# Where a division and its transpose stand between two outer products: two places in a four-run mixture-of-experts kernel

## The chip, the cores and the metric

The kernel runs as one program on the 8 cores of one Trainium2 chip, each core on its own 2 of the 16 sequences. The metric is the device time of the slowest core in microseconds. Before the change the median of three runs is 292.92 us (292.51 to 292.93).

## The reference

The input is 16 sequences of 256 tokens by 128 channels. Six blocks are added to x one after another: a feed-forward, a recurrent mixer with attention, the same feed-forward, a mixture of experts, a gated linear recurrence, and the same mixture of experts again.

```python
x = x + 0.5 * ffn(layernorm(x)); x = x + mixer(layernorm(x)); x = x + 0.5 * ffn(layernorm(x))
x = x + 0.5 * moe(layernorm(x)); x = x + gla(layernorm(x)); x = x + 0.5 * moe(layernorm(x))
# moe, 8 heads of 64, 8 experts: every token picks one expert per head
gates = sigmoid(x @ w_gate); sel = argmax(gates); gm = one_hot(sel) * gates
values = einsum('bhne,ehdk,bnd->bhnk', gm, value_experts, x)
out = einsum('bhij,bhjk->bhik', softmax(causal(q k^T / 8)), values)
out = einsum('bhne,ehkd,bhnk->bhnd', gm, output_experts, out).sum(heads)
# gla, 16 heads of 8: S = exp(gk) * S + k v^T, o = S q, for every token in turn
```

## The kernel before, in words

A core holds its two sequences as two 128-token tiles each. The mixture of experts is passed four times: runs 0 and 1 are the first mixture of sequences 0 and 1, runs 2 and 3 the second mixture of the same two. Each run has something else laid beside it: run 0 the rest of the mixer of sequence 1, run 1 the linear recurrence of sequence 0, run 2 that of sequence 1, run 3 nothing.

There is no planner. Each engine has its own instruction order, written out by hand. A run is a list of points: heads are points 1 to 8, turned heads 9 to 16, weigh 17, the 16 steps of the expert outputs 18 to 33. The work beside it is a generator that yields the point at which its next piece may be issued; `beside.until(p)` issues all pieces whose point is at most p. The points of the linear recurrence are the table GLA_AT (line 63), one list for each engine.

In a run (`moe_tensor`, `moe_scalar`, `moe_vector`; 16 expert products, 16 selections, 8 heads):

- TensorE makes expert product j (three passes, L1117 to L1119) into one of two banks in turn, VectorE copies of it the rows that chose this expert (selection j, L1284, a predicated copy). Expert product j waits until selection j-2 has emptied its bank. Products 0 to 7 stand behind the scores of the heads, 8 to 15 behind the turned heads.
- ScalarE makes the exponentials of each head with their row sums (L1215). TensorE turns the exponentials of head h (three transposes, L1143), ScalarE copies them scaled (L1224); the turning of head h waits for the copy of head h-1.
- The division of the factors is on VectorE: reciprocal of the row sums (L1313) and multiplication by the chosen gate (L1314), when all eight heads have their sums. TensorE turns the 128x16 factors (L1133), ScalarE copies them (L1231), and SyncE stores them to DRAM (L1263) and loads them back spread over 64 rows each (L1269, four loads).
- Weigh (L1156) multiplies the turned exponentials with the selected values. VectorE multiplies the result with the loaded factors (L1322) and then with the masks of the chosen experts (L1330); TensorE multiplies that with the output weights (L1170).

The turn stands behind expert product 8+h for the h that COEFS_AT names for the run, and the division behind selection 8+h-1.

The linear recurrence beside runs 1 and 2 makes its states in four chunks: TensorE spreads the values (L452), VectorE makes the outer product with the keys (L463) and two scans over the tokens (L476). After the second chunk GpSimd multiplies the first half of the states with the queries (L485, 128x1024), after the fourth the second half. TensorE sums these products (L495). The first sums have point 13, the second 16, ahead of weigh. On TensorE the spreads stand at GLA_AT["tensor"][3] to [6], the gate matmuls (L1400) at [7], the sums at [8] and [9]; on VectorE the outer products stand at GLA_AT["vector"][3] to [6].

A wait on one of these engines holds everything behind it on that engine.

Of the kernel before, what the change touches and what calls it, by code (L numbers as in the profile page):

```python
# [59 lines left out]
END = 1000  # L60


GLA_AT = {"tensor": (2.5, 4, 4.5, 6.5, 7, 8, 10, 11, 13, 16, 17, 22, 23), "scalar": (2, 3, 4, 4, 4, 5, 17, 17, 20, 20, 27),
          "pool": (0, 4, 12, 12, 17, 17, 21), "vector": (0, 0.5, 4.5, 7, 8, 10, 12, 20, 22, 25)}


FRONT_STEPS = 15
# [16 lines left out]
def of(i, n=1, per=1):  # L84

    return i * per + n
# [47 lines left out]
def seq(k, n):  # L134
    return k.x[:, n * TILES:(n + 1) * TILES, :]


def flat(ap):
    return ap.rearrange("p t c -> p (t c)")
# [224 lines left out]
def ffn_pool(pool, k, s, j, at=(0, 0)):  # L364
    n = j % B
    yield at[0]
    ln_power(pool, k, s, n, j)
    yield at[1]
    if j == 0:
        pool.wait_ge(k.fold.b_ready, 1)  # L370

    pool.wait_ge(s.norm_ready, j + 1)
    pool.tensor_tensor(seq(k, n), seq(k, n), k.b_ffn[:].unsqueeze(1).broadcast_to([P, TILES, C]), ALU.add).then_inc(s.biased, 1)
# [544 lines left out]
Q_BANKS, K_BANKS, LOGIT_BANKS = E_BANKS, ((4, 2), (6, 5)), (1, 7)  # L918
ORDER = [(t, e) for e in range(NE) for t in range(TILES)]

COEFS_AT = (2, 1, 1, 1)


def moe_stage(nc, k):
# [110 lines left out]
def moe_front_pool(pool, k, s, r, at):  # L1035
    n = r % B
    yield at[0]
    ln_power(pool, k, s, n, r)
    yield at[1]
    pool.wait_ge(s.nT_ready, r + 1)  # L1040
    pool.tensor_tensor(s.n_low[:, n, :], s.nT[:, n, :], s.n_high[:, n, :].bitcast(F32), ALU.subtract).then_inc(s.low_ready, 1)
# [33 lines left out]
def moe_tensor(pe, k, s, r, beside, following):  # L1075
# [29 lines left out]
    def expert_values(j):  # L1105

        t, e = ORDER[j]

        if j == 0:
            pe.wait_ge(s.gate_exp_ready, r + 1)  # L1110
        elif j >= 2:
            pe.wait_ge(s.selected, of(r, j - 1, SEL))
        if r == 0 and t == 0:
            pe.wait_ge(k.experts_split, e + 1)
        high, low = (part[:, n, t * P:(t + 1) * P] for part in (s.n_high, s.n_low))
        out = e_banks[j % 2][:, :]
        pe.matmul(out, high, k.experts_high[:, e, :], start=True, stop=False)  # L1117
        pe.matmul(out, high, k.experts_low[:, e, :], start=False, stop=False)  # L1118
        pe.matmul(out, low, k.experts_high[:, e, :], start=False, stop=True).then_inc(s.experts_ready, 1)  # L1119
# [10 lines left out]
    def turn_coefs():  # L1130

        pe.wait_ge(s.coef_ready, r + 1)
        pe.transpose(s_banks[2][0:TILES * EH, T:T + P], s.coef[:], w["ident"]).then_inc(s.coefs_turned, 1)  # L1133
# [54 lines left out]
    for h in range(EH):  # L1188
        turn_probs(h)
        expert_values(EH + h)  # L1190
        if h == COEFS_AT[r]:
            turn_coefs()
# [11 lines left out]
def moe_scalar(act, k, s, r, beside, following):  # L1204
# [14 lines left out]
    for h in range(EH):  # L1219
# [6 lines left out]
        ins.then_inc(s.probsT_ready, 1)  # L1226
        if h == COEFS_AT[r]:
            act.wait_ge(s.coefs_turned, r + 1)
# [45 lines left out]
def moe_vector(dve, chain, k, s, r, beside, following):  # L1274
    n = r % B
    s_banks, e_banks, acc = [k.bank[b] for b in S_BANKS], [k.bank[b] for b in E_BANKS], k.bank[S_BANKS[2]]

    def select(j):

        t, e = ORDER[j]  # L1280
        dve.wait_ge(s.experts_ready, of(r, j + 1, SEL))
        if j >= TILES:
            dve.wait_ge(s.selected, of(r, j - TILES + 1, SEL))
        dve.copy_predicated(s.values[:, t, :, :], s.onehot[:, t, :, e:e + 1].bitcast(U32).broadcast_to([P, EH, EK]),  # L1284
                            e_banks[j % 2][:, :].rearrange("p (h e) -> p h e", e=EK)).then_inc(s.selected, 1)

    def largest(h):
        if h == 0 and r == 0:
            dve.wait_ge(k.loaded["moe_masks"], 16)
            dve.wait_ge(k.mixer.pv_done, GROUPS)  # L1290
        elif h == 0:
            dve.wait_ge(s.probs_turned, of(r, 0, EH))
        dve.wait_ge(s.rows_ready, of(r, h + 1, EH))
        for t in range(TILES):
            at = slice(t * P, t * T + P)
            ins = dve.tensor_tensor_reduce(s.probs[:, h, at], s_banks[h % 3][:, at], k.w["mask_rows"][:, at], -1.0, -MASKED,  # L1296
                                           ALU.add, ALU.min, s.minus_max[:, h, t:t + 1])
        ins.then_inc(s.max_done, 1)

    beside.until(AT_START)  # L1300
    dve.wait_ge(s.onehot_ready, r + 1)
    for p in range(PAIRS):
        largest(2 * p)
        largest(2 * p + 1)
        beside.until(AT_HEAD + 2 * p - 0.5)
        for h in (2 * p, 2 * p + 1):
            select(h)
            beside.until(AT_HEAD + h)
    for h in range(EH):
        select(EH + h)  # L1310
        if h == COEFS_AT[r] - 1:
            dve.wait_ge(s.exp_done, of(r, EH, EH))
            chain.link(dve.reciprocal(s.coef[:], s.sums[:]))  # L1313
            dve.tensor_tensor(s.coef[:], s.coef[:], s.top_gate[:], ALU.mult).then_inc(s.coef_ready, 1)  # L1314
        beside.until(AT_PROBS + h)
    beside.until(AT_WEIGH)
    for g in range(SPREADS):
        if g in (0, 2):
            b = g // 2
            dve.wait_ge(s.coefs_loaded[b], 32 * (r + 1))  # L1320
            dve.wait_ge(s.o_ready, of(r, b + 1, 2))
            dve.tensor_tensor(s.oT[:, 2 * b:2 * b + 2, :].rearrange("p g t -> p (g t)"), e_banks[b][:, :],  # L1322
                              s.coefs[:, 2 * b:2 * b + 2, :].rearrange("p g t -> p (g t)"), ALU.mult).then_inc(s.oT_ready, 1)
            dve.wait_ge(s.oT_ready, of(r, b + 1, 2))
        if g == 0:
            dve.wait_ge(s.masks_loaded, 16 * EH * (r + 1))
        if of(r, g - 2, SPREADS) > 0:
            dve.wait_ge(s.picked_used, of(r, g - 2, SPREADS))
        p, e = g // (NE // 2), 2 * (g % (NE // 2))
        dve.tensor_tensor(s.picked[g % 3], s.masks[:, p, e:e + 2, :],  # L1330
                          s.oT[:, p, :].unsqueeze(1).broadcast_to([P, 2, T]), ALU.mult).then_inc(s.picked_ready, 1)
        beside.until(AT_OUT + g)
        following.until(AT_OUT + g)
    dve.wait_ge(s.picked_used, of(r, SPREADS, SPREADS))
    dve.scalar_tensor_tensor(flat(seq(k, n)), acc[:, 0:TILES * C], 0.5, flat(seq(k, n)), ALU.mult, ALU.add).then_inc(s.x_done, 1)
# [185 lines left out]
def build(nc, dram, shapes, out):  # L1521
    k = Stage(nc, None, "all")
    with ExitStack() as stack, nc.Block() as block:
# [68 lines left out]
        def _(pe):  # L1592
# [9 lines left out]
            second.base = RUN  # L1602
            others = (lambda: second, lambda: Beside(gla_tensor(pe, k, gla, 0, GLA_AT["tensor"])), lambda: Beside(gla_tensor(pe, k, gla, 1, GLA_AT["tensor"])), lambda: nothing)
            for r in range(MOE_RUNS):
# [7 lines left out]
        def _(act):  # L1612
# [13 lines left out]
            others = (lambda: second,  # L1626
                      lambda: Beside(gla_scalar(act, chain, k, gla, 0, GLA_AT["scalar"])), lambda: Beside(gla_scalar(act, chain, k, gla, 1, GLA_AT["scalar"])),
                      lambda: nothing)
# [8 lines left out]
        def _(pool):  # L1637
# [5 lines left out]
            Beside(ffn_pool(pool, k, ffn, 2), moe_front_pool(pool, k, moe, 0, (0, 0))).until(END)  # L1643
            others = (lambda: Beside(ffn_pool(pool, k, ffn, 3, FFN_AT["pool"]), base=RUN), lambda: Beside(gla_pool(pool, k, gla, 0, GLA_AT["pool"])),
                      lambda: Beside(gla_pool(pool, k, gla, 1, GLA_AT["pool"])), lambda: nothing)
            for r in range(MOE_RUNS):
# [7 lines left out]
        def _(dve):  # L1654
# [14 lines left out]
            for point in range(RUN):  # L1669
# [3 lines left out]
                if point == 1:  # L1673
                    temp_vector(dve, chain, k, f)
                second.until(point)
            second.base = RUN
            others = (lambda: second, lambda: Beside(gla_vector(dve, chain, k, gla, 0, GLA_AT["vector"])), lambda: Beside(gla_vector(dve, chain, k, gla, 1, GLA_AT["vector"])),
                      lambda: nothing)
            for r in range(MOE_RUNS):
                beside = others[r]()  # L1680
                following = (Beside(moe_front_vector(dve, chain, k, moe, r + 1, FRONT_AT["vector"])) if r + 1 < MOE_RUNS
                             else nothing)
                moe_vector(dve, chain, k, moe, r, beside, following)
                beside.until(END)
                following.until(END)
# [80 lines left out]
```

## Time and profile before

| | |
|---|---|
| profiled execution | 292.8 us |
| span of its slowest core | 291.0 us (all cores 288.7 to 291.0) |
| TensorE busy | 262.2 us, 90% of the span |
| VectorE busy | 211.5 us, 73% |
| ScalarE busy | 126.3 us, 43% |
| GpSimd busy | 56.4 us, 19% |
| chain that ended last | TensorE 58%, VectorE 26%, issue 6%, ScalarE 5%, GpSimd 3% |

All rows are of one execution on its slowest core, in microseconds from the first instruction. The chain that ended last is followed back from the last instruction to what released each step, so its shares say which engine held the end, where busy shares do not. The granted clock is the share of TensorE's full 2.4 GHz that it was given; 0.50 is 1.2 GHz.

### The profile page before, as it was taken

What the parts mean: (1) busy time and instruction counts of PE and PEld (TensorE: products, weight loads), DVE (VectorE), ACT (ScalarE), POOL (GpSimd) and SP (SyncE); (2) the same over time, 40 slices, a digit from 0 to 9 for tenths busy, and PEclk for the clock granted to TensorE, in tenths of its full rate; (3) what the DMA queues carried; (4) which work ended last, traced back from release to release, by engine and by line L of the source; (5) the groups of instructions that cost most, each with busy time, mean ns of one, the idle gap of its engine ahead of it and who ended that gap; (6) DMA issues with size and microseconds to landing.
All of it is one profiled execution on the core that took longest, in us unless ns stands there. A gap on an engine that the chain in (4) does not pass through costs nothing.

```text
span 291.0 us, 5164 instructions; the slowest of 8 cores (288.7 to 291.0 us)
## 1 busy us (share of the span) xinstructions
PE 262.2 (90%) x1933; PEld 201.5 (69%) x1933; DVE 211.5 (73%) x522; ACT 126.3 (43%) x360; POOL 56.4 (19%) x55
## 2 busy tenths in 40 slices
PE   8888799998799999999994998999859989999996
PEld 6566586547665557989573777886646788867795
DVE  2658977938377547967889678677996776796773
ACT  2155265832369983021791440327814304277100
POOL 4313006991100000120013222100133121000000
PEclk9899999999799999999996899999968999999999
DMA  6995000000007511000570200006602000065200
GB/s 157 320 329 205 0 2 0 3 0 2 0 0 164 132 34 42 2 0 2 124 171 3 72 0 2 0 0 160 136 3 74 0 0 2 23 160 133 72 2 18
DMA packets 7561, 18.57 MB, mean 64 GB/s; under 512 B 1072, under 2 KB 4592, under 8 KB 7280
## 3 DMA queue, kind: packets, MB, share of 16 engines
q1 hardware_dynamic: 7536, 18.24, 23.3%
q8 instruction: 15, 0.25, 0.3%
q14 instruction: 10, 0.08, 0.1%
HBM read 17.81 MB, written 0.43 MB: 63 GB/s over the span
## 4 chain that ended last, share of the span: by engine, by line
PE 58%; DVE 26%; issue 6%; ACT 5%; POOL 3%; POOLq 0%; ACTq 0%; DVEq 0%
PE bank L1170 15%; PE bank L191 5%; PE bank L1117 5%; DVE all_states L476 4%; PE bank L1119 4%; PE bank L1118 4%; PE bank L809 3%; DVE mixer_vaug L1284 3%; PE bank L1143 3%; PE bank L793 2%; DVE all_turned_place L1330 2%; PE bank L973 2%; PE bank L1156 2%; PE bank L616 2%; DVE mixer_probs L1322 1%
## 5 line engine op out<-in xcount | busy, mean ns | idle before, releaser
L1284 DVE COPY_PREDICATED mixer_vaug<-moe_onehot,bank 128x512 f32<-128x512 uint32 x64 | 45.4, 730 | 18.3 <-PE bank L1119 18.2
L1170 PE MATMUL bank<-all_pack_moe_o,all_turned_place 128*128 128x128 f32 x352 | 44.7, 278 | 1.4 <-DVE all_turned_place L1330 0.9
L1170 PEld LDWEIGHTS bank<-all_pack_moe_o,all_turned_place 128*128 128x128 f32 x352 | 41.5, 192 | 3.4 <-DVE all_turned_place L1330 1.7
L191 PE MATMUL bank<-all_clock_rows 128*128 128x256 bf16 x275 | 38.6, 289 | 1.1 <-POOL all_clock_rows L239 1.1
L1330 DVE TENSOR_TENSOR all_turned_place<-moe_masks,mixer_probs 128x512 f32<-128x512 bf16 x44 | 31.5, 739 | 8.7 <-PE bank L1170 8.3
L1117 PE MATMUL bank<-all_experts_high,moe_n_high 128*128 128x512 f32 x64 | 31.0, 484 | 3.0 <-DVE mixer_vaug L1284 2.9
L191 PEld LDWEIGHTS bank<-all_clock_rows 128*128 128x128 bf16 x275 | 26.9, 103 | 9.6 <-issue 2.9
L1215 ACT ACTIVATE mixer_probs<-mixer_probs,moe_minus_max 128x128 f32<-128x128 f32 x64 | 28.3, 443 | 5.1 <-DVE moe_minus_max L1296 5.0
L1224 ACT ACTIVATE all_turned_place<-bank,moe_top_gate 128x256 f32<-128x256 f32 x64 | 23.4, 417 | 14.5 <-PE bank L1143 14.1
L476 DVE TENSOR_TENSOR_SCAN all_states<-all_decay,all_states 128x256 f32<-128x256 f32 x32 | 26.0, 855 | 0.5
L174 POOL TENSOR_TENSOR all_rstd<-all_var_eps,all_minus_half 128x2 f32<-128x2 f32 x12 | 9.5, 789 | 85.3 <-DVE all_var_eps L169 85.2
L1119 PE MATMUL bank<-all_experts_high,moe_n_low 128*128 128x512 f32 x64 | 25.8, 404 | 0.0
L1118 PE MATMUL bank<-all_low_moe_v,moe_n_high 128*128 128x512 f32 x64 | 25.8, 404 | 0.0
L1170 PE MATMUL bank<-all_pack_moe_o,moe_picked 128*128 128x128 f32 x160 | 21.7, 278 | 0.7 <-DVE moe_picked L1330 0.7
L485 POOL TENSOR_TENSOR all_prod<-all_states,all_qT 128x1024 f32<-128x1024 f32 x6 | 14.2, 2363 | 41.1 <-DVE all_states L476 41.1
L1296 DVE CUSTOM_DVE_ANT_0 mixer_probs<-bank,all_pack_moe_masks 128x128 f32<-128x128 f32 x64 | 19.0, 354 | 3.5 <-PE bank L1102 3.1
L1170 PEld LDWEIGHTS bank<-all_pack_moe_o,moe_picked 128*128 128x128 f32 x160 | 19.5, 192 | 1.2 <-DVE moe_picked L1330 1.2
L1117 PEld LDWEIGHTS bank<-all_experts_high,moe_n_high 128*128 128x128 f32 x64 | 12.6, 198 | 8.9 <-DVE mixer_vaug L1284 6.1
L1143 PE MATMUL bank<-all_pack_ffn,mixer_probs 128*128 128x128 f32 x96 | 17.5, 295 | 0.0
L1143 PEld LDWEIGHTS bank<-all_pack_ffn,mixer_probs 128*128 128x128 f32 x96 | 12.7, 151 | 5.1 <-ACT all_turned_place L1224 2.1
L1330 DVE TENSOR_TENSOR moe_picked<-moe_masks,mixer_probs 128x512 f32<-128x512 bf16 x20 | 13.8, 689 | 2.6 <-PE bank L1170 2.3
L1119 PEld LDWEIGHTS bank<-all_experts_high,moe_n_low 128*128 128x128 f32 x64 | 12.4, 194 | 2.9
(212 smaller groups left out, 444.6 us busy)
## 6 DMA issues: line engine op xcount, KB each, us to landing
moe_masks<-masks_out SPq DMA_DIRECT2D x32, 256.0 KB, 6.1
all_pack_moe_v<-in_moe_v SPq DMA_DIRECT2D x1, 2048.0 KB, 16.9
all_pack_moe_o<-in_moe_o SPq DMA_DIRECT2D x1, 2048.0 KB, 21.7
moe_coefs<-coefs_out SPq DMA_DIRECT2D x16, 128.0 KB, 3.1
all_pack_mix_back<-in_mix_back SPq DMA_DIRECT2D x1, 640.0 KB, 9.4
all_pack_moe_front<-in_moe_front SPq DMA_DIRECT2D x1, 608.0 KB, 11.0
all_pack_mix_front<-in_mix_front SPq DMA_DIRECT2D x1, 581.5 KB, 7.6
all_pack_gla<-in_gla SPq DMA_DIRECT2D x1, 520.5 KB, 22.3
```

What stands on the lines that cost most here:

```text
L191: pe.matmul(k.bank[bank][:, T:2 * T], k.clock_rows[:, 0:P], k.clock_rows[:], start=fresh, stop=True, skip_group_check=True)
L476: dve.tensor_tensor_scan(s.M[:, e, :], s.decay[:, n, :], s.kv[:, e, :], 0.0, ALU.mult, ALU.add).then_inc(s.scan_done, 1)
L1117: pe.matmul(out, high, k.experts_high[:, e, :], start=True, stop=False)
L1118: pe.matmul(out, high, k.experts_low[:, e, :], start=False, stop=False)
L1119: pe.matmul(out, low, k.experts_high[:, e, :], start=False, stop=True).then_inc(s.experts_ready, 1)
L1143: ins = pe.transpose(s_banks[h % 2][:, b * P:(b + 1) * P], s.probs[:, h, b * P:(b + 1) * P], w["ident"])
L1170: ins = pe.matmul(acc[:, t * C:(t + 1) * C], s.picked[g % 3][:, j, t * P:(t + 1) * P], w["moe_o"][:, p, e + j, :], start=(g == 0 and j == ...
L1215: ins = act.activation(s.probs[:, h, at], s.probs[:, h, at], ACT.Exp, scale=-1.0, bias=s.minus_max[:, h, t:t + 1], accum_out=s.sums[:, t * ...
L1224: ins = act.activation(s.probsT[:, h, at], s_banks[h % 2][:, at], ACT.Copy, scale=s.top_gate[:, t * EH + h:t * EH + h + 1])
L1284: dve.copy_predicated(s.values[:, t, :, :], s.onehot[:, t, :, e:e + 1].bitcast(U32).broadcast_to([P, EH, EK]), e_banks[j % 2][:, :].rearra ...
L1296: ins = dve.tensor_tensor_reduce(s.probs[:, h, at], s_banks[h % 3][:, at], k.w["mask_rows"][:, at], -1.0, -MASKED, ALU.add, ALU.min, s.min ...
L1330: dve.tensor_tensor(s.picked[g % 3], s.masks[:, p, e:e + 2, :], s.oT[:, p, :].unsqueeze(1).broadcast_to([P, 2, T]), ALU.mult).then_inc(s.p ...
```

## The change

In runs 1 and 2 the two entries of COEFS_AT become 2, and the division's place is written as that entry less (1, 2, 2, 1): it stays behind selection 8 in runs 1, 2 and 3 and behind selection 9 in run 0. The turn of the factors on TensorE and its copy on ScalarE go behind turned head 2 in runs 1 and 2. In GLA_AT, VectorE's outer product 1 goes from point 8 (behind selection 7) to point 9 (behind selection 8 and the division), TensorE's spread 1 from point 7 to 8 and spread 2 from 8 to 9.

```diff
-GLA_AT = {"tensor": (2.5, 4, 4.5, 6.5, 7, 8, 10, 11, 13, 16, 17, 22, 23), "scalar": (2, 3, 4, 4, 4, 5, 17, 17, 20, 20, 27),
-          "pool": (0, 4, 12, 12, 17, 17, 21), "vector": (0, 0.5, 4.5, 7, 8, 10, 12, 20, 22, 25)}
+GLA_AT = {"tensor": (2.5, 4, 4.5, 6.5, 8, 9, 10, 11, 13, 16, 17, 22, 23), "scalar": (2, 3, 4, 4, 4, 5, 17, 17, 20, 20, 27),
+          "pool": (0, 4, 12, 12, 17, 17, 21), "vector": (0, 0.5, 4.5, 7, 9, 10, 12, 20, 22, 25)}
...
-COEFS_AT = (2, 1, 1, 1)
+COEFS_AT = (2, 2, 2, 1)
...
     for h in range(EH):
         select(EH + h)
-        if h == COEFS_AT[r] - 1:
+        if h == COEFS_AT[r] - (1, 2, 2, 1)[r]:
             dve.wait_ge(s.exp_done, of(r, EH, EH))
             chain.link(dve.reciprocal(s.coef[:], s.sums[:]))
             dve.tensor_tensor(s.coef[:], s.coef[:], s.top_gate[:], ALU.mult).then_inc(s.coef_ready, 1)
```

## Rows read from the trace of the kernel before

**Rows 1.** List of waits, whole span: engine line, releaser: us, times, longest.

```profile
PE bank L1133 <- DVE moe_coef L1314: 6.8, 2, 3.4
```

**Rows 2.** Timeline, VectorE, run 1: start, us, engine, line, operation, tiles, shapes, idle before.

```profile
152.77 0.70 DVE L1284 COPY_PREDICATED mixer_vaug<-moe_onehot,bank 128x512 f32<-128x512 uint32 x1
153.36 0.68 DVE L463 TENSOR_TENSOR all_states<-bank,all_kT 128x512 f32<-128x512 f32 x1
...
155.86 0.24 DVE L1313 RECIPROCAL moe_coef<-moe_sums 128x16 f32<-128x16 f32 x1
156.14 1.67 DVE L1314 TENSOR_TENSOR moe_coef<-moe_coef,moe_top_gate 128x16 f32<-128x16 f32 x1
...
160.63 0.73 DVE L1284 COPY_PREDICATED mixer_vaug<-moe_onehot,bank 128x512 f32<-128x512 uint32 x1 [0.31 <-PE bank L1119]
162.82 0.74 DVE L1284 COPY_PREDICATED mixer_vaug<-moe_onehot,bank 128x512 f32<-128x512 uint32 x1 [1.46 <-PE bank L1119]
163.46 0.67 DVE L463 TENSOR_TENSOR all_states<-bank,all_kT 128x512 f32<-128x512 f32 x1
164.16 1.27 DVE L476 TENSOR_TENSOR_SCAN all_states<-all_decay,all_states 128x256 f32<-128x256 f32 x2
165.35 1.34 DVE L1284 COPY_PREDICATED mixer_vaug<-moe_onehot,bank 128x512 f32<-128x512 uint32 x2
```

**Rows 3.** One tile's instructions, moe_coef: least, median and greatest ns of four.

```profile
L1314 DVE TENSOR_TENSOR moe_coef<-moe_coef,moe_top_gate x4: 174/922/1731, 102.8 to 263.4; 128x16 f32<-128x16 f32 x4
```

**Rows 4.** Timeline, GpSimd: products of the scanned states, mixer and run 1.

```profile
26.76 2.35 POOL L485 TENSOR_TENSOR all_prod<-all_states,all_qT 128x1024 f32<-128x1024 f32 x1 [8.94 <-DVE all_states L476]
...
155.43 2.34 POOL L485 TENSOR_TENSOR all_prod<-all_states,all_qT 128x1024 f32<-128x1024 f32 x1 [6.80 <-DVE all_states L476]
165.52 2.39 POOL L485 TENSOR_TENSOR all_prod<-all_states,all_qT 128x1024 f32<-128x1024 f32 x1 [7.75 <-DVE all_states L476]
```

**Rows 5.** Timeline, TensorE, run 1: expert product 9, its last pass, the turn.

```profile
153.53 0.50 PE L1117 MATMUL bank<-all_experts_high,moe_n_high 128*128 128x512 f32 x1 [1.20 <-DVE mixer_vaug L1284]
...
154.09 0.39 PE L1119 MATMUL bank<-all_experts_high,moe_n_low 128*128 128x512 f32 x1
157.86 0.38 PE L1133 MATMUL bank<-all_pack_ffn,moe_coef 128*16 128x128 f32 x1 [3.37 <-DVE moe_coef L1314]
```

**Rows 6.** Stretches of run 1: busy us by engine, then granted clock, DMA.

```profile
153.50:158.00 4.50, 1.10 (x5) 0.63 (x5) 4.43 (x7) 0.00 (x0) 2.34 (x1) 0.68 0.00 0
158.00:162.00 4.00, 4.00 (x17) 3.71 (x17) 3.02 (x5) 1.00 (x3) 0.00 (x0) 0.50 0.03 6
162.00:168.60 6.60, 6.36 (x44) 3.96 (x43) 5.04 (x8) 4.06 (x12) 2.39 (x1) 1.00 0.23 79
```

**Rows 7.** Chain that ended last, runs 1 and 2: start, us, what.

```profile
159.31 0.43 PE bank L1117
...
167.08 0.33 PE bank L1143 x3
167.41 0.23 PE bank L1117
...
168.10 0.57 PE bank L495 x8
168.67 1.48 PE bank L1156 x16
...
226.16 1.48 PE bank L1156 x16
```

**Rows 8.** Timeline, ScalarE, run 1: first scaled copies of turned heads.

```profile
151.62 1.48 ACT L1224 ACTIVATE all_turned_place<-bank,moe_top_gate 128x256 f32<-128x256 f32 x4
```

**Rows 9.** Timeline, VectorE, mixer: two scans during GpSimd's product.

```profile
27.37 2.87 DVE L476 TENSOR_TENSOR_SCAN all_states<-all_decay,all_states 128x256 f32<-128x256 f32 x2
```

**Rows 10.** Timeline, VectorE, run 2: selection 7.

```profile
209.77 0.70 DVE L1284 COPY_PREDICATED mixer_vaug<-moe_onehot,bank 128x512 f32<-128x512 uint32 x1
```

**Rows 11.** Timeline of SyncE, and the page's DMA issues: the factors' loads.

```profile
162.02 2.53 SPq L1269 DMA_DIRECT2D moe_coefs<-coefs_out  x4
...
moe_coefs<-coefs_out SPq DMA_DIRECT2D x16, 128.0 KB, 3.1
```

## The prediction

> **What bounds the kernel now.** I read the chain of waits first. Most of it is TensorE in long unbroken stretches, but in runs 1 and 2 it passes through VectorE, from the scans over the second value selections to the division of the factors, and comes back to TensorE at L1133, the turn of the factors. The list of waits gives that turn 6.8 us in two waits, the longest 3.4 [rows 1]: one in each of the runs that the change touches. Then I read the orders of VectorE and TensorE side by side in run 1. Selections, heads and expert products are counted from 0, and so are the four outer products of the scan part. VectorE does selection 7 (152.77), outer product 1 (153.36) with its two scans, selection 8, the reciprocal (155.86) and the multiplication (156.14) without a pause [rows 2]. The multiplication of 128x16 takes 1.67 us, while the shortest of the four takes 0.174 [rows 2, 3]: it ends as GpSimd's product of the scanned states, 155.43 to 157.77, ends [rows 4]. TensorE finishes expert product 9 (153.53, last pass ended 154.49) and stands 3.37 us before the turn at 157.86 [rows 5]. The granted clock is 0.68 on average from 153.5 to 158, 0.50 (1.2 GHz) from 158 to 162 and 1.00 (2.4 GHz) after [rows 6]: a mean of 0.68 over 4.5 us means some 2.9 us low, so the fall comes near 155.1. At the low level the three passes of an expert product follow at 0.43 us each, at the high one at 0.23 [rows 7], so TensorE is late afterwards too, and selection 11 waits 1.46 us for expert product 11 [rows 2]. So two engines hold the stage in turn, and each edit must be followed on both until weigh, the matmuls of L1156 at 168.67 and 226.16 [rows 7].
>
> **The change part by part.** In runs 1 and 2 it adds no instruction and removes none. VectorE's outer product 1 goes behind selection 8 and the division; TensorE's spreads 1 and 2 go one place back; the turn of the factors and ScalarE's copy of it go behind turned head 2. Run 0 keeps its division (2-1 before and after), and run 3 keeps everything.
>
> *VectorE's new order.* Steps from start to start: selection 0.59 (152.77 to 153.36); outer product 0.70 (163.46 to 164.16); two scans 1.19 (164.16 to 165.35); reciprocal 0.28 (155.86 to 156.14) [rows 2]; multiplication 0.17 when alone [rows 3]. From selection 7 at 152.77: selection 8 at 153.36, reciprocal 153.95, multiplication 154.23, outer product 1 at 154.40, its scans 155.10, selection 9 at 156.29, outer product 2 at 156.88, its scans due 157.58. The division's wait for all exponentials costs nothing: ScalarE had begun scaling turned heads, which stand behind its last exponential, at 151.62 [rows 8], 2.3 us before 153.95.
>
> *The stall that moves.* GpSimd's first product starts 1.36 us behind the scans' start (165.52 after 164.16 [rows 2, 4]), so now at 156.46, and lasts 2.34 [rows 4], to 158.80. The multiplication is ahead of it and gets its 1.5 us back. But the scans of outer product 2, which ran free before, are now due 1.2 us before the product's end. The nearest row: a scan pair started at 27.37 under the product of 26.76 to 29.11, and took 2.87 us in place of 1.27, to 30.24, 1.13 after the product [rows 2, 4, 9]. I take that: the pair ends at 159.93 and the next selection starts 0.08 before it (1.27 against 1.19). From the sides: free scans would be 1.08 us earlier; a full product's wait on top, 2.34, would be the most. Selection 10 then starts at 159.85 instead of 160.63: the VectorE queue alone gains only 0.8.
>
> *TensorE's new order.* Behind expert product 9 come spread 3, turned head 2, expert product 10, the turn (factors ready at 154.4), the gate matmuls (outer product 1 done at 155.1) and turned head 3: none is late. Expert product 11 waits for selection 9, 156.29 + 0.75 = 157.04 (0.75 as from 152.77 to 153.53 [rows 2, 5]), and is done at 158.0. So selection 11 finds it ready and its 1.46 us go: 160.44; outer product 3 at 161.03, scans 161.73, selection 12 at 162.92 instead of 165.35. That is 2.4 us, and GpSimd's second product is earlier by as much, as are its sums (168.10) and weigh behind them [rows 2, 4, 7]: 166.25. In run 2 selection 7 stands at 209.77 [rows 10], 57.00 after run 1's, and the same sum gives weigh at 223.25 against 226.16: 2.9 us. With the clock held, 5.3 us in both.
>
> *The clock.* What is late next is expert product 12: it needs selection 10, now 159.85 + 0.75 = 160.60, and TensorE has nothing from about 158.2: 2.4 us idle, behind another 0.8 before expert product 11. No row has just that. One idle of 1.20 us (ahead of 153.53) was followed by passes at the full rate, one of 3.37 by the fall [rows 5, 6]. 2.4 lies a little nearer to 3.37, so I take a fall, with as much work in it as before, the 4.1 us from 157.86 to 162: until about 164.7. At 1.8 times (0.43 to 0.23): expert product 12 1.28, the first sums 0.57 x 1.8 = 1.03, a turned head 0.33 x 1.8 = 0.6, expert product 13 1.28, done 164.8; then at full rate turned head, expert product 14, head, expert product 15, second sums: 0.33 + 0.70 + 0.33 + 0.70 + 0.57 = 2.6 [rows 7]: weigh at 167.4, 1.15 behind 166.25. The bounds are 0 and the rival below. I take it in both runs, since the slowest of eight cores makes the time: 2 x 1.15 = 2.3.
>
> The Trainium skill ("TensorE: Matmul & The Clock Gate", "Why this matters for your kernels") asks only that idle gaps between bursts be kept short, and the new one is shorter than those that it warns of. By that the clock holds and the whole 5.3 us stay; it is the first rival below.
>
> *The factors' way round by DMA.* The turn moves from 157.86 to about 155.5 although it stands a head later, so copy, store and loads are earlier too. Even at the old time, the four loads issued from 162.02 to 164.55 with 3.1 us to landing are there at about 167.1 [rows 11], and their multiplication needs weigh's first half, 0.7 to 1.5 us behind weigh. No cost. SP's queue has nothing else in between.
>
> *Sum.* 5.3 - 2.3 = 3.0 us. Behind weigh all work hangs on work of the same run, so the shift stays. The profiled execution took 292.8 us: a span of 291.0 and 1.8 around it; the median of the runs is 292.92. 292.8 - 3.0 = 289.8.
>
> **Rivals.**
> *The clock holds* (chance 0.18). For it: the idle is a third shorter than the one that brought the fall. Against: two idle stretches stand close together and eight cores must all escape. 292.8 - 5.3 = 287.5.
> *The scans run free* (0.07). For it: nothing in this stage shows a scan under a product. Against: [rows 9]. Each run gains 1.1 more, and the idle before expert product 12 shrinks to 1.3: 292.8 - 5.3 - 2.2 = 285.3.
> *The VectorE queue gives all there is* (0.12): TensorE is late enough that selection 11 still waits, as in the kernel before. Only the 0.8 of selection 10 stays: 292.8 - 1.6 = 291.2. Against: expert product 11 has 2.4 us in hand.
> *The division was not the wait that counts* (0.04): selection 9 or the second product follows something else and weigh does not move: 292.8.
> *Slower: the low clock reaches weigh* (0.04). Before, the low stretch lay under work that VectorE kept late in any case; now it starts behind the idle, ahead of expert product 12, and from there to weigh's end there is 4.93 + 1.48 = 6.4 us of TensorE work. Wholly low that is 11.5 us: 172.1 against 168.67 + 1.48 = 170.15, so 2.0 slower, and 1.5 in run 2: 296.3. It decides from 7 us low onwards (160.6 + 6.4 + 0.45 x 7 = 170.15), against 4.1 of work seen before.
>
> **How the numbers follow.** The forecast has 0.55; its own range, with the clock's cost between a half and one and a half of mine, is 288.6 to 291.0. Against 0.18 at 287.5, 0.07 at 285.3, 0.12 at 291.2 and 0.08 at 292.8 or above, the range 287.2 to 291.5 leaves out about 2 in 10. 0.2% (0.6 us) is what a measurement of this kernel tells from no change. Faster by more: 0.92; within: 0.04; slower: 0.04.
>
> **What would show it.** The multiplication of L1314 at 0.17 us in all four runs, and the turn's wait gone from the list. A scan pair of over 2 us under the first product in runs 1 and 2; a pair of 1.27 there would refute that step. TensorE idle 2 to 3 us before expert product 12, and the granted clock there at 0.50 in several cores. From selection 7 to weigh 14.6 us in place of 15.9 (run 1) and 16.4 (run 2), 13.5 on a core whose clock holds. The forecast is wrong if weigh moves by under 0.6 us, or if the stage behind it, weigh to weigh, grows.

## The result, and the profile after

The changed kernel takes 290.37 us (median of four runs, 290.07 to 290.62) against 292.85: a ratio of 0.9917 (95% interval 0.9900 to 0.9935), some 2.4 us or 0.8% faster. The profiled execution takes 290.23 us, its slowest core spans 288.4 us, and the other cores lie between 284.1 and 288.4. The forecast was 289.8 with a range of 287.2 to 291.5.

VectorE in run 1 on the slowest core, core 4, as in [rows 2]. "x2" in the first line is selections 7 and 8 in one:

```profile
151.90 1.31 DVE L1284 COPY_PREDICATED mixer_vaug<-moe_onehot,bank 128x512 f32<-128x512 uint32 x2
153.10 0.23 DVE L1313 RECIPROCAL moe_coef<-moe_sums 128x16 f32<-128x16 f32 x1
153.37 0.18 DVE L1314 TENSOR_TENSOR moe_coef<-moe_coef,moe_top_gate 128x16 f32<-128x16 f32 x1
153.46 0.68 DVE L463 TENSOR_TENSOR all_states<-bank,all_kT 128x512 f32<-128x512 f32 x1
154.18 1.27 DVE L476 TENSOR_TENSOR_SCAN all_states<-all_decay,all_states 128x256 f32<-128x256 f32 x2
155.37 0.70 DVE L1284 COPY_PREDICATED mixer_vaug<-moe_onehot,bank 128x512 f32<-128x512 uint32 x1
155.97 0.67 DVE L463 TENSOR_TENSOR all_states<-bank,all_kT 128x512 f32<-128x512 f32 x1
156.68 2.36 DVE L476 TENSOR_TENSOR_SCAN all_states<-all_decay,all_states 128x256 f32<-128x256 f32 x2
158.96 1.30 DVE L1284 COPY_PREDICATED mixer_vaug<-moe_onehot,bank 128x512 f32<-128x512 uint32 x2
160.16 0.67 DVE L463 TENSOR_TENSOR all_states<-bank,all_kT 128x512 f32<-128x512 f32 x1
160.86 1.27 DVE L476 TENSOR_TENSOR_SCAN all_states<-all_decay,all_states 128x256 f32<-128x256 f32 x2
162.05 0.71 DVE L1284 COPY_PREDICATED mixer_vaug<-moe_onehot,bank 128x512 f32<-128x512 uint32 x1
```

The multiplication is down to 0.18 us, and the scans of outer product 2 are up to 2.36. GpSimd's first product, which ran from 155.43 to 157.77 before [rows 4], now runs from 155.53 to 157.90. It starts behind the division and ends during these scans:

```profile
155.53 2.37 POOL L485 TENSOR_TENSOR all_prod<-all_states,all_qT 128x1024 f32<-128x1024 f32 x1 [7.79 <-DVE all_states L476]
162.21 2.38 POOL L485 TENSOR_TENSOR all_prod<-all_states,all_qT 128x1024 f32<-128x1024 f32 x1 [4.31 <-DVE all_states L476]
```

TensorE on the same core in run 1: the lines that show idle before them, from expert product 9 on, and weigh, against [rows 5]:

```profile
152.65 0.50 PE L1117 MATMUL bank<-all_experts_high,moe_n_high 128*128 128x512 f32 x1 [1.03 <-DVE mixer_vaug L1284]
156.13 0.50 PE L1117 MATMUL bank<-all_experts_high,moe_n_high 128*128 128x512 f32 x1 [0.37 <-DVE mixer_vaug L1284]
159.70 0.50 PE L1117 MATMUL bank<-all_experts_high,moe_n_high 128*128 128x512 f32 x1 [2.29 <-DVE mixer_vaug L1284]
166.46 0.76 PE L1156 MATMUL bank<-all_turned_place,mixer_vaug 128*64 128x256 f32 x6
```

The turn of the factors no longer appears in the list of waits of TensorE, where it had 6.8 us [rows 1]. In its place stands expert product 12 with 2.29 us, behind selection 10. The stretches around it, in run 1 and in run 2 (busy us of TensorE, its weight loads, VectorE, ScalarE, GpSimd; granted clock; DMA share and GB/s), against [rows 6]:

```profile
157.40:160.30 2.90, 0.61 (x4) 0.48 (x3) 2.90 (x5) 0.73 (x2) 0.51 (x1) 1.00 0.45 131
160.30:163.70 3.40, 3.40 (x16) 1.79 (x15) 2.42 (x4) 0.73 (x2) 1.49 (x1) 0.50 0.15 47
163.70:166.40 2.70, 2.70 (x21) 1.71 (x19) 1.88 (x3) 1.79 (x6) 0.89 (x1) 0.99 0.00 0
...
213.10:215.50 2.40, 0.06 (x2) 0.01 (x1) 2.40 (x4) 0.73 (x2) 0.59 (x1) 0.88 0.16 32
215.50:221.70 6.20, 6.20 (x23) 4.05 (x24) 3.75 (x6) 1.46 (x4) 2.36 (x1) 0.50 0.22 75
```

TensorE is idle for most of 157.4 to 160.3, and the clock then stands at 0.50 (1.2 GHz) for 3.4 us; in run 2 it does so for all of 6.2 us of work. Core 3, the fastest, has the same idle and no low clock:

```profile
156.00:160.00 4.00, 1.72 (x12) 0.96 (x14) 4.00 (x5) 0.73 (x2) 1.13 (x1) 1.00 0.33 105
160.00:164.40 4.40, 4.31 (x34) 2.64 (x26) 3.67 (x7) 2.48 (x7) 2.39 (x1) 1.00 0.17 27
```

In what follows "the stage" is the time from the start of selection 7 to the start of weigh's first matmul, worked out for every core from the two starts: on core 4, run 1, 166.46 - 151.90 = 14.56.

| kernel | stage, run 1, all cores | stage, run 2, all cores | ratio to before (95%) |
|---|---|---|---|
| before | 15.12 to 16.15 | 15.99 to 16.46 | 1 |
| changed | 13.41 to 14.66 | 13.47 to 15.96 | 0.9917 (0.9900 to 0.9935) |
| VectorE's half | 13.41 to 14.67 | 13.46 to 15.90 | 0.9929 (0.9900 to 0.9959) |
| TensorE's half | 13.84 to 14.35 | 13.97 to 14.16 | 0.9860 (0.9836 to 0.9884) |
| changed, idle filled | 13.41 to 13.43 | 13.47 to 13.49 | 0.9828 (0.9801 to 0.9856) |
| changed, short product | 12.31 to 12.34 | 12.39 to 13.55 | 0.9744 (0.9715 to 0.9773) |
| before, idle filled | 13.91 to 13.94 | 13.97 to 13.99 | 0.9870 (0.9854 to 0.9886) |
| outer product 2 later | 12.79 to 12.82 | 12.86 to 14.43 | 0.9800 (0.9785 to 0.9816) |
| division first | 12.90 to 14.36 | 12.96 to 13.65 | 0.9818 (0.9790 to 0.9846) |
| division first, outer product 2 early | 12.79 to 13.42 | 12.86 to 13.44 | 0.9814 (0.9783 to 0.9845) |
| outer product 2 later, idle filled | 12.81 to 12.83 | 12.88 to 12.89 | 0.9774 (0.9758 to 0.9791) |

From weigh in run 2 to the end of the span it takes 64.9 us on the slowest core, before (core 7) and after (core 4). On some cores of the other versions it takes up to 1.5 us more, for a reason that is shown below with the division straight behind selection 7. Times below are the ratio times 292.9 where no other is given; in some executions, whatever the kernel, the cores of one die run some per cent longer at a lower granted clock, and the ratios leave these out.

### The profile page after: what moved, and what is told of

The parts are those of the page before. It is cut to its first block, busy times and chain, and to the rows that moved or that the text cites. A ratio compares the mean times of both kernels' runs of the same rounds, so it can differ in the third digit from the quotient of the medians.

```text
span 288.4 us, 5164 instructions; the slowest of 8 cores (284.1 to 288.4 us)
## 1 busy us (share of the span) xinstructions
PE 260.4 (90%) x1933; PEld 198.3 (69%) x1933; DVE 210.2 (73%) x522; ACT 126.1 (44%) x360; POOL 56.4 (20%) x55
## 4 chain that ended last, share of the span: by engine, by line
PE 57%; DVE 27%; issue 7%; ACT 5%; POOL 3%; POOLq 0%; DVEq 0%; ACTq 0%
PE bank L1170 15%; PE bank L1117 5%; PE bank L191 4%; DVE all_states L476 4%; PE bank L1119 4%; PE bank L1118 4%; DVE mixer_vaug L1284 4%; PE bank L809 3%; PE bank L1143 3%; PE bank L793 2%; DVE all_turned_place L1330 2%; PE bank L1156 2%; DVE all_norm L183 2%; PE bank L973 2%; DVE mixer_probs L1322 1%
## 5 line engine op out<-in xcount | busy, mean ns | idle before, releaser
L476 DVE TENSOR_TENSOR_SCAN all_states<-all_decay,all_states 128x256 f32<-128x256 f32 x32 | 28.2, 922 | 0.5
```

What stands on the lines that cost most here:

```text
L476: dve.tensor_tensor_scan(s.M[:, e, :], s.decay[:, n, :], s.kv[:, e, :], 0.0, ALU.mult, ALU.add).then_inc(s.scan_done, 1)
```

## The experiments

**VectorE's half alone.** Only the table entry of outer product 1 is changed.

```diff
-"vector": (0, 0.5, 4.5, 7, 8, 10, 12, 20, 22, 25)
+"vector": (0, 0.5, 4.5, 7, 9, 10, 12, 20, 22, 25)
```

> Only VectorE's half of the change: outer product 1 behind the division; TensorE's spreads and the turn of the factors stand as in the kernel before. Theory (the gain comes from the division standing ahead of GpSimd's first product; the turn's new place is worth nothing): the factors are ready at about the end of expert product 9, the turn waits under 0.3 us, and the time is that of the changed kernel, 290.4 within 0.4. Rival (the turn behind head 2 carries the gain): the turn still holds TensorE and the time is 291.5 or more. What speaks for another outcome still: none of the two, if TensorE's idle ahead of expert product 12 differs.

290.8 us, not to be told from the changed kernel. Its stages take the same three lengths as those of the changed kernel: 13.4 where the clock holds, 14.6 with one low stretch, 15.9 with a longer one. The list of waits (core 2) has the same entries for the expert products, and none for the turn, whose weight load waits 0.4 us in each of the two runs:

```profile
PEld bank L1117 <- DVE mixer_vaug L1284: 11.2, 13, 2.6
PE bank L1117 <- DVE mixer_vaug L1284: 7.5, 6, 2.3
```

Once the division is ahead of GpSimd's product, the places of the turn and of the spreads are worth nothing that can be measured.

**TensorE's half alone.** Everything of the change but VectorE's table entry.

```diff
-"vector": (0, 0.5, 4.5, 7, 9, 10, 12, 20, 22, 25)
+"vector": (0, 0.5, 4.5, 7, 8, 10, 12, 20, 22, 25)
```

> Only TensorE's and ScalarE's half of the change: the turn of the factors behind turned head 2, spreads 1 and 2 one place back; VectorE keeps outer product 1 ahead of the division. The multiplication should again take about 1.7 us under GpSimd's product. Theory A (the long idle of TensorE and the low clock behind it are what costs; VectorE's stall of 1.5 us and the one of 1.1 us that took its place are nearly the same): expert product 10 now fills part of the wait, no idle of TensorE is over 1.6 us, the clock holds, selection 7 to weigh takes 13.8 to 14.0 us in both runs on all cores, and the time is 288.5 to 289.3, faster than the changed kernel. Theory B (the order on VectorE is what counts): 292 or more, or at best 291.2, slower than the changed kernel.

288.8 us: this half alone gains more (1.4%) than both together (0.8%), and the intervals don't touch. VectorE does just what it did before, stall included (core 0, run 1):

```profile
156.18 1.69 DVE L1314 TENSOR_TENSOR moe_coef<-moe_coef,moe_top_gate 128x16 f32<-128x16 f32 x1
```

TensorE's one wait of 3.37 us has become several of about 1 us, with work between them:

```profile
153.57 0.50 PE L1117 MATMUL bank<-all_experts_high,moe_n_high 128*128 128x512 f32 x1 [1.03 <-DVE mixer_vaug L1284]
156.07 0.50 PE L1117 MATMUL bank<-all_experts_high,moe_n_high 128*128 128x512 f32 x1 [0.97 <-DVE mixer_vaug L1284]
157.93 0.28 PE L1133 MATMUL bank<-all_pack_ffn,moe_coef 128*16 128x128 f32 x1 [0.89 <-DVE moe_coef L1314]
161.06 0.50 PE L1117 MATMUL bank<-all_experts_high,moe_n_high 128*128 128x512 f32 x1 [1.07 <-DVE mixer_vaug L1284]
```

The stretch that stood at 0.50 before [rows 6], in the same columns:

```profile
158.00:162.00 4.00, 2.93 (x21) 2.12 (x24) 3.97 (x7) 1.73 (x5) 0.00 (x0) 1.00 0.05 15
```

It is at 1.00 on this core. Theory B falls, since this version is faster than the changed kernel. But the clock did not hold on all cores, as theory A had it: it fell in the stage on cores 3, 5, 6 and 7 in run 1 and on 0, 6 and 7 in run 2. What it cost differs. On core 7, run 1, it stayed low for 6.8 us from 154.1, and the stage took 14.35 instead of 13.84. On core 6, run 1, it was low for 3.4 us, and the stage took 13.84 all the same, as on core 0, since VectorE was busy throughout (3.37 of 3.40 us) and set the pace:

```profile
158.10:161.50 3.40, 3.40 (x15) 3.00 (x14) 3.37 (x7) 1.05 (x4) 0.00 (x0) 0.51 0.03 7
```

So the low clock comes on fewer cores than in the changed kernel (7 of 16 passes against 12), and costs at most 0.5 us where it comes.

**The changed kernel with its idle filled.**

```diff
         turn_probs(h)
+        if h == 4 and r in (1, 2):
+            keep_clock(pe, k, 7, 18)
         expert_values(EH + h)
```

> The changed kernel with 18 matmuls on zeros (128x256, some 0.11 us each at the high clock) ahead of expert product 12 in runs 1 and 2, where TensorE stands idle for 2.3 us; they write half a bank that nobody reads. Theory A (the idle brings the low clock, and that costs 1 us in run 1 and over 2 us in run 2 on the slowest cores): the granted clock holds in this stage on all cores, selection 7 to weigh takes 13.4 us as on core 3 of the changed kernel, and the time is 286.0 to 287.3. Rival (TensorE waits for VectorE there in any case, and the low clock is hidden): 290.4 within 0.4.

0.9828, some 287.9 us. The clock holds on all eight cores in both runs, and the stage takes 13.41 to 13.49 everywhere. On core 5, the slowest, as in the stretches above:

```profile
157.40:160.30 2.90, 2.72 (x23) 2.12 (x21) 2.88 (x4) 0.73 (x2) 1.24 (x1) 1.00 0.15 49
160.30:163.70 3.40, 3.16 (x21) 1.93 (x22) 3.37 (x7) 0.92 (x3) 0.74 (x1) 1.00 0.35 118
```

So no VectorE wait hid the low clock of the changed kernel, and it costs 0.9917 - 0.9828 = 0.9%, 2.6 us. The time came out 0.6 us above what was expected, and three things point that way. The expected stage was that of core 3, which had no low clock from 76 to 80 us either; cores that had one there, core 5 among them, lose about a microsecond ahead of this stage, and in ten of the eleven profiles of this study at least one core did. Core 5 also lost 0.4 us in run 3, as explained below. And the time outside the slowest core's span was 1.9 to 2.5 us in this version, against 1.7 to 1.8 in the others; where that comes from is not shown.

**The first product cut short.** GpSimd multiplies one row of states of four; the other three rows of the product are left out, and the sums read the one row four times.

```diff
     e = slice(D // 2 * half, D // 2 * (half + 1))
...
+    if s.name == "gla" and half == 0:
+        e = slice(0, 1)
...
```

> The changed kernel with GpSimd's first product of each linear recurrence cut to one row of states of four (128x256 in place of 128x1024; its sums then add that row four times, so this part of the computation is left out). Theory A (the scans of outer product 2 are held by that product, and their stall makes TensorE's idle): the scan pair takes 1.27 us in place of 2.36, the idle ahead of expert product 12 falls from 2.3 to about 1.2 us, the clock holds, selection 7 to weigh takes 12.3 us and the time is 284 to 285.5. Rival (the scans are late for another reason, their own queue or their data): they still end near 159 us and the time stays at 290.4; if the stall goes but the clock still falls, about 288.

285.4 us. With a product of 0.73 us, the scans due under it before run free, and the idle ahead of expert product 12 is 1.21 us (core 1, run 1; the edit moves the lines behind it by two):

```profile
156.40 0.73 POOL L487 TENSOR_TENSOR all_prod<-all_states,all_qT 128x256 f32<-128x256 f32 x1 [7.80 <-DVE all_states L476]
...
157.54 1.27 DVE L476 TENSOR_TENSOR_SCAN all_states<-all_decay,all_states 128x256 f32<-128x256 f32 x2
...
159.49 0.50 PE L1119 MATMUL bank<-all_experts_high,moe_n_high 128*128 128x512 f32 x1 [1.21 <-DVE mixer_vaug L1286]
```

The stall of the scans is GpSimd's product, and it makes 1.1 of the changed kernel's 2.29 us of idle (2.36 - 1.27 = 1.09 on VectorE). Between the stages with the clock held, 13.42 and 12.33, lie the same 1.09 us. The clock held on all cores in run 1 and on seven of eight in run 2; on core 1 it fell there behind an idle of 1.27 us, and the stage took 13.55.

**The kernel before with its idle filled.**

```diff
         if h == COEFS_AT[r]:
+            if r in (1, 2):
+                pe.wait_ge(k.gla.kv_done, of(r - 1, 2, D))
+                keep_clock(pe, k, 5, 28)
             turn_coefs()
```

> The kernel before with 28 matmuls on zeros ahead of the turn of the factors in runs 1 and 2, where TensorE stands idle for 3.4 us; order and waits are otherwise those of the kernel before. Theory A (of the change's 2.5 us hardly any comes from the order of work itself; it comes from a shorter idle of TensorE and less low clock): the clock holds, selection 7 to weigh takes 13.8 to 14.0 us in place of 14.8 to 16.5, and the time is 288.2 to 289.2, faster than the changed kernel, with the multiplication still at 1.7 us and the turn still waiting. Rival (the wait of the turn itself is what the change took away): 292.8 within 0.5.

289.1 us, with the order of the kernel before, its turn still behind a multiplication of 1.66 to 1.74 us. The added wait is for the first outer product, which reads the bank that the zeros are written to; it had ended long before. TensorE works on zeros until just before the turn, and expert product 10 behind it runs at the high rate (core 2, run 1; the edit moves the lines behind it by three):

```profile
154.30 3.23 PE L191 MATMUL bank<-all_clock_rows 128*128 128x256 bf16 x28
157.83 0.28 PE L1133 MATMUL bank<-all_pack_ffn,moe_coef 128*16 128x128 f32 x1 [0.30 <-DVE moe_coef L1317]
...
158.43 0.48 PE L1117 MATMUL bank<-all_experts_high,moe_n_high 128*128 128x512 f32 x1
158.75 0.40 PE L1118 MATMUL bank<-all_low_moe_v,moe_n_high 128*128 128x512 f32 x1
158.99 0.39 PE L1119 MATMUL bank<-all_experts_high,moe_n_low 128*128 128x512 f32 x1
```

That gains 1.3%, more than the change, and the clock holds in this stage on all cores. The wait of the turn for the division was never worth its 3.4 us; most of what it cost was the low clock.

**Outer product 2 behind selection 10.**

```diff
-"vector": (0, 0.5, 4.5, 7, 9, 10, 12, 20, 22, 25)
+"vector": (0, 0.5, 4.5, 7, 9, 11, 12, 20, 22, 25)
```

> The changed kernel with VectorE's outer product 2 behind selection 10 (point 11 in place of 10). Its scans are then due some 0.6 us before GpSimd's product ends in place of 1.2, and selection 10 no longer stands behind the stall, so expert product 12 has no idle of over 1 us before it. Theory A: the scan pair takes some 1.8 us, selection 7 to weigh 12.8 us, up to 14.1 on a core where an idle of 1.5 us that is left ahead of expert product 14 brings the low clock; time 285.9 to 287.5. Rival (outer product 2 is then late itself, and with it the third and the second product): 290 or more.

287.0 us (median 286.91). One selection more lies under the product, and the scans wait 0.49 us in place of 1.09 (core 6):

```profile
154.71 1.33 DVE L1284 COPY_PREDICATED mixer_vaug<-moe_onehot,bank 128x512 f32<-128x512 uint32 x2
155.94 0.67 DVE L463 TENSOR_TENSOR all_states<-bank,all_kT 128x512 f32<-128x512 f32 x1
156.65 1.76 DVE L476 TENSOR_TENSOR_SCAN all_states<-all_decay,all_states 128x256 f32<-128x256 f32 x2
```

On two cores (4 and 6) the clock fell in run 2 behind the 1.21 us that are left ahead of expert product 14; behind the same 1.21 us in run 1 it fell on none.

**The division straight behind selection 7**, with outer product 2 behind selection 10 in the first version and behind selection 9 in the second.

```diff
+            if r in (1, 2) and h == EH - 1:
+                divide()
             beside.until(AT_HEAD + h)
...
-"vector": (0, 0.5, 4.5, 7, 9, 10, 12, 20, 22, 25)
+"vector": (0, 0.5, 4.5, 7, 8, 11, 12, 20, 22, 25)
```

> On VectorE in runs 1 and 2: selection 7, division, outer product 1, selections 8, 9, 10, outer product 2; the rest as in the changed kernel. The division is ahead of the first product, and three selections, which read PSUM, lie under it. Theory A: multiplication 0.17 us, all scan pairs 1.27 us, no idle of TensorE over 1.5 us, the clock holds on all cores, selection 7 to weigh 12.9 us in both runs, time 286.0 to 287.0, the fastest version that leaves nothing out. Rival (the division now waits for the last exponentials, or the scans of outer product 1 come too late for the gate matmuls): multiplication free but selection 8 late, 288 or more.

> As the kernel with the division straight behind selection 7, but outer product 2 behind selection 9 as in the changed kernel, so that its scans fall into GpSimd's product. Theory A (the stall is harmless where TensorE has an expert product in hand): the scan pair takes some 2.4 us again, selection 7 to weigh 12.8 to 13.0 us, time within 0.5 of the version with outer product 2 behind selection 10. Rival (any stall of the scans costs its length): 1.1 us more in each run, 288.5 to 289.

287.6 and 287.5 us: neither is better than the version before, and they are not to be told apart. The first has all scans at 1.27 us and by its ratio still misses its expected 286.0 to 287.0; its profiled execution took 286.9. For one thing the clock did not hold: it fell near 154 on two cores. Selection 8 now stands behind the scans of outer product 1, and expert product 10 waits for it (core 2):

```profile
154.67 0.80 PE L1117 MATMUL bank<-all_experts_high,moe_n_high 128*128 128x512 f32 x1 [1.35 <-DVE mixer_vaug L1284]
```

The stretch from there, in the columns of [rows 6]:

```profile
154.00:160.80 6.80, 6.13 (x20) 4.85 (x20) 5.22 (x9) 1.82 (x6) 2.37 (x1) 0.50 0.05 13
```

But core 0, with core 7 the slowest of the profiled execution (285.1 us), had no low clock in its span; its stages took 12.91 and 12.96. It lost 1.15 us in run 3, where VectorE waited for the last of the factors' loads, 2.42 us in place of the 1.26 for weigh that the changed kernel has there (core 0):

```profile
266.20 0.69 DVE L1327 TENSOR_TENSOR mixer_probs<-bank,moe_coefs 128x512 f32<-128x512 f32 x1 [2.42 <-DMA moe_coefs<-coefs_out]
```

In the changed kernel no core lost more than 0.1 us that way; in seven of the nine experiments one to four cores lost 0.3 to 1.5 us behind weigh of run 2. Why these loads land later there is not shown.

In the second version a scan pair takes 1.75 us, not 2.4: the product starts earlier too, behind outer product 1. Where the clock holds, its stage (12.8) is as short as the first's (12.9), so this stall of 0.5 us costs nothing. On core 2 the clock fell near 154 here too.

**Outer product 2 later, and the idle left filled**, with 9 matmuls on zeros ahead of expert product 14.

> The version with outer product 2 behind selection 10, and 9 matmuls on zeros ahead of expert product 14 in runs 1 and 2, where 1.2 us of idle are left that two of eight cores paid for with a low clock in run 2 (14.4 us from selection 7 to weigh in place of 12.9). Theory A: no low clock in this stage, 12.8 and 12.9 us on all cores; the slowest core is then one that lost a microsecond near 76 us, as some did in every run, so the time falls by 0 to 0.5 against the version without: 286.3 to 286.9. Rival (that idle is not what brings the low clock): two or more cores still at 14 us, time as without.

286.5 us (median; 286.3 to 286.7), ratio 0.9774: the lowest of the versions that leave nothing out, 2.3% below the kernel before and 1.4% below the changed one, though its interval meets that of the version without the fill. The stage is 12.81 to 12.89 on all sixteen passes.

## Why the prediction was right, and where it was not

- **VectorE's order.** Right to 0.1 us. Core 4 was at selection 7 at 151.90, 0.87 ahead of core 7 before, which had a low clock from 76.6 to 80.0 us; less that 0.87, the forecast put the multiplication at 153.36 (153.37), GpSimd's product at 155.59 (155.53), selection 10 at 158.98 (158.96), outer product 3 at 160.16 (160.16) and selection 12 at 162.05 (162.05).
- **The stall that moves.** Right: 1.27 us became 2.36, forecast from the one pair under a product in the mixer [rows 9]. The short product shows the cause.
- **TensorE's order.** The idle ahead of expert product 12 was forecast at 2.4 us and is 2.29; the turn waits for nothing in either run.
- **The clock, run 1.** It fell, as forecast: the stage is 14.56 on core 4 and 13.41 on core 3, a cost of 1.15 us. That this is the forecast figure to the hundredth is luck in part: the low stretch was 3.4 us (160.3 to 163.7), not the 4.1 of the sum. The reason that it gave for the fall, that 2.4 us of idle is nearer to 3.37 than to 1.20, was weak: in the kernel before, the clock fell near 155.1, some 0.6 us into the idle that ended at 157.86, and in later versions it fell on some cores at idle stretches of 1.0 to 1.35 us. The tip of the Trainium skill ("TensorE: Matmul & The Clock Gate", "Why this matters for your kernels") warns only of longer idle gaps than this one. The trace does not agree: in run 1 the clock fell at the 2.29 us on seven of eight cores. The first rival is what core 3 alone did: a span of 284.1.
- **The clock, run 2.** The term that was mis-sized. The forecast gave both runs 4.1 us of work at the low clock and 1.15 us of cost. On cores 1 and 4 the clock stayed low for 6.2 us of work, and the stage took 15.8 and 16.0 where 13.5 is what the clock held would give: 2.3 and 2.5 us. That is 1.3 more than forecast on core 4, less the 0.87 that it was ahead: 0.5, which is what is missing between the 3.0 forecast and the 2.5 measured. Cores 0, 5 and 6 had one short stretch at 1.15 to 1.25 us in each run, as forecast, but had lost their microsecond near 76 us already; their spans, 288.0 to 288.1, are nearly as long. Against core 7 before, which lost it too, they are the forecast 3.0 us shorter.
- **What the gain was put down to.** The sum came out near, but its 5.3 us are not the worth of the order of work. They are counted from stages with the old low clock in them (15.9 and 16.4) to one with the clock held (13.5). The prediction names the low level as the reason why TensorE is late and selection 11 waits 1.46 us, but never prices it. With the clock held on both sides the order is worth 13.92 - 13.42 = 0.5 us in run 1 and 13.98 - 13.48 = 0.5 in run 2, 1.0 in all; by the times, 0.9870 - 0.9828 = 1.2 us, a difference of two ratios whose intervals just meet. The rest of the 5.3 was the old low clock going. By the times the low clock costs 1.3%, 3.8 us, before and 0.9%, 2.6 us, after. So about half of the gain is order and half is clock, an estimate to some tenths of a microsecond, as single cores also lose time in run 3; and neither is the wait at L1133 as such.
- **The DMA way of the factors.** Right: the loads are issued at 156.87 in place of 162.02 and no wait for them appears.
- **The slower rival** did not come: even the low stretch that lay on 6.2 us of work (run 2, core 4) ended at 221.7, before weigh at 223.57.

## What to carry to other kernels

A wait of TensorE has two prices, the idle itself and the clock behind it, and here the second was the larger. It is paid only where TensorE sets the pace behind the wait: with TensorE's half alone, 3.4 us at the low clock cost core 6 nothing. Where an engine waits for another one that is busy throughout, ask not only when the wait ends but what it may do meanwhile: moving the waiting instruction back by one piece of work (TensorE's half alone), or matmuls on zeros in the gap, gained more than bringing forward what it waited for. Two halves of a change can work against each other, so time each alone; and where GpSimd's long operation on SBUF must run, lay VectorE's reads of PSUM under it and its scans outside.

## What the runs showed of the hardware

On the changed kernel's core 4, a predicated copy from PSUM (0.70 us, 155.37) and an outer product with one operand in PSUM (0.67, 155.97) run at their usual length under GpSimd's product. Two scans of SBUF operands do not: due at 156.68, they end at 159.04, 1.14 us behind the product, where a free pair takes 1.27.

In the changed kernel the low clock came at an idle of 2.29 us on seven of eight cores in run 1 and not on the eighth, and at one of 2.35 us on five of eight in run 2. With outer product 2 behind selection 10 it came at 1.21 us on two of eight in run 2 and on none in run 1. It started in the idle on some cores and up to 1.6 us behind it on others. It lay on 3.4 us of work on some cores and on some 6 us on others, with the same instructions at the same distances. Which core pays how much differs from core to core and from run 1 to run 2 of the same core, while the time is that of the slowest of eight. A version that leaves no such idle therefore gains more on the slowest core (288.4 to 286.0 us with the changed kernel's idle filled) than on the mean of the cores (287.0 to 285.0).
